# Routing a mixture of experts by token group: the first group's slots inside the output stage, the second's among the shared tiles

**Profiler page.** How to read it: one execution, slowest core, us unless ns; L and a number is a source line. 1 busy time by engine, 2 the same in 40 slices (tenths; PEclk the granted TensorE clock), 3 DMA queues, 4 the chain that set the end, 5 groups by cost and what they waited for, 6 DMA issues and landing times. The chain is left out here.

```text
span 1739.7 us, 27499 instructions
## 1 busy us (share of the span) xinstructions
PE 1494.4 (86%) x8921; PEld 996.4 (57%) x8921; DVE 1014.1 (58%) x1799; ACT 743.8 (43%) x1770; POOL 321.9 (19%) x399
## 2 busy tenths in 40 slices
PE   6999999999986485679999999994968858999993
PEld 5677777777765243234444444442336747888882
DVE  6546445455442478657777667663405555667776
ACT  3512421421410343046766756763744423455543
POOL 3100100100101243000000000000006647504336
PEclk9999999999988788579999999997989869999997
DMA  4000100100101375643534423473035503535424
GB/s 136 25 25 1 48 24 0 48 24 0 49 1 43 98 257 165 159 121 69 101 77 87 95 67 80 94 243 72 14 111 171 179 18 122 170 105 159 147 91 137
DMA packets 119471, 158.06 MB, mean 91 GB/s; under 512 B 14348, under 2 KB 92556, under 8 KB 116284
## 3 DMA queue, kind: packets, MB, share of 16 engines
q1 hardware_dynamic: 113212, 139.77, 27.9%
q0 software_dynamic: 6144, 16.79, 3.1%
HBM read 89.97 MB, written 66.06 MB: 90 GB/s over the span
## 5 line engine op out<-in xcount | busy, mean ns | idle before, releaser
L1050 DVE TENSOR_REDUCE sm_mx<-sm_psMax 128x2 f32<-128x1024 f32 (+3 forms) x384 | 354.3, 954 | 191.0 <-PE sm_psMax L1137 96.2
L1103 ACT ACTIVATE pt<-sm_psS 128x512 f32<-128x512 f32 (+3 forms) x768 | 328.1, 494 | 205.0 <-PE sm_psS L1195 163.7
L1192 PE MATMUL sm_psS<-sm_qs,sm_ks 99*128 99x512 bf16 (+3 forms) x768 | 215.8, 334 | 42.2 <-DMA sm_qs<-sm_mt 35.5
L1137 PE MATMUL sm_psMax<-sm_ks,sm_qs 96*128 96x512 bf16 (+3 forms) x768 | 218.2, 348 | 26.1 <-DMA sm_vp<-v_rows 20.6
L1192 PEld LDWEIGHTS sm_psS<-sm_qs,sm_ks 99*128 99x128 bf16 x768 | 69.4, 98 | 215.1 <-ACT pt L1103 133.0
L1178 PE MATMUL sm_psO<-pt,sm_vp 128*32 128x512 f32 (+3 forms) x1536 | 164.2, 500 | 3.2 <-ACT sm_yb L1089 2.3
L1137 PEld LDWEIGHTS sm_psMax<-sm_ks,sm_qs 96*128 96x128 bf16 x768 | 73.4, 102 | 84.0 <-issue 27.1
L463 PE MATMUL psX<-xs,kf 128*128 128x257 f32 x512 | 116.0, 380 | 0.0
L515 PE MATMUL psX<-kx,qf 128*128 128x256 f32 x512 | 115.9, 389 | 0.0
L515 PEld LDWEIGHTS psX<-kx,qf 128*128 128x128 f32 x512 | 100.2, 197 | 14.8
L1140 PE MATMUL sm_psMax<-sm_mask,sm_ident 128*128 128x128 bf16 x512 | 108.5, 230 | 0.0
(11 more groups left out here) (254 smaller groups left out, 2832.7 us busy)
## 6 DMA issues: line engine op xcount, KB each, us to landing
x_slots<-sm_clear SPq DMA_DIRECT2D x2, 4864.0 KB, 24.4
ex_xg<-x_slots SPq DMA_DIRECT2D x76, 128.0 KB, 2.1
y_slots<-ex_y_rows SPq DMA_DIRECT2D x76, 128.0 KB
v_rows<-lp_vs SPq DMA_DIRECT2D x4, 2048.0 KB, 10.9
sm_vp<-v_rows SPq DMA_DIRECT2D x16, 512.0 KB
y_cols<-sm_yb SPq DMA_DIRECT2D x32, 256.0 KB, 2.4
rt_yT<-y_cols SPq DMA_DIRECT2D x8, 1024.0 KB, 7.0
k_parts<-lp_part SPq DMA_DIRECT2D x24, 256.0 KB, 2.4
```

The source lines that it names most:

```text
L1050: dve.tensor_reduce(mx[par][:, part, i, 2 * jj:2 * jj + 2], psA[u % 2][:, :, 0:w], AX.X, ALU.max).then_inc(max_used, 1)
L1103: nc.scalar.activation(pt[:, k % 3, j, 0:n], psB[(k * GH + j) % 3][:, 0:n], ACT.Exp).then_inc(e_ready, 1)
L1137: last = pe.matmul(psA[u % 2][:, a, 0:w], q[0:QK_ROWS, j, i * P:(i + 1) * P], kk[0:QK_ROWS, j, part * HALF:part * HALF + w], start=True, s ...
L1192: done = pe.matmul(psB[(k * GH + j) % 3][:, 0:n], ks[g][:, j, i * P:(i + 1) * P], qs[g][:, j, q0:q0 + n], start=True, stop=not diagonal)
```

**Old kernel.**

| what | us |
|---|---|
| median of three runs (1741.78 to 1742.89) | 1742.63 |
| the profiled execution's own time | 1741.4 |
| its span in the profile | 1739.7 |
| TensorE (PE) busy | 1494.4 |
| VectorE (DVE) busy | 1014.1 |
| ScalarE (ACT) busy | 743.8 |
| GpSimd (POOL) busy | 321.9 |

**Task.**

```python
def rmsnorm(x, w):
    norm = jnp.sqrt(jnp.mean(x * x, axis=-1, keepdims=True)) + EPS
    return x / norm * w
...
def moe(xn, Wg_s, Wu_s, Wd_s, Wg_r, Wu_r, Wd_r, W_router, routing_bias):
    xt = xn.reshape(B * S, H)
    shared = silu(xt @ Wg_s) * (xt @ Wu_s) @ Wd_s
    logits = xt @ W_router + routing_bias
    probs = jax.nn.sigmoid(logits)
    scores, idx = jax.lax.top_k(probs, TOPK)
    scores = scores / jnp.sum(scores, axis=-1, keepdims=True)
    wts = jnp.sum(jax.nn.one_hot(idx, ER, dtype=xt.dtype) * scores[..., None], axis=1)
    g = jnp.einsum('th,ehi->tei', xt, Wg_r)
    u = jnp.einsum('th,ehi->tei', xt, Wu_r)
    hmid = silu(g) * u
    combined = jnp.einsum('tei,eih,te->th', hmid, Wd_r, wts)
    return (shared + combined).reshape(B, S, H)
x = x + mla(rmsnorm(x, w_ln1), ...)
x = x + moe(rmsnorm(x, w_ln2), ...)
...
x = _layernorm(x + _L0_ffn_ref(x, ...))
```

**Patch.** The routing becomes a function of its own that works on one group at a time, with its own constants and scratch tiles; its steps are called from both stages. The first group's steps run in blocks 4 and 5 of the output stage, the second group's in the first seven iterations of the experts' loop. The two groups' scatters stay at the start of GpSimd's program of the experts. To free a PSUM bank for the second group's ranks, the down product has one buffer in place of two. The residual rows of x1 are loaded straight into the rows of `acc`, a block earlier, and not into a tile that the sum has to free. ScalarE's copies of the last expert's weights no longer come after the sigmoid.

```diff
+def routing(nc, ctx, logit, xn_all, sw, idx, tile_e, slots_dram):
...
+    def shares(act, g):
+        s, n = cols(g)
+        act.wait_ge(l_used, GROUP_COLS[g][1] // TT)
+        if g >= 1:
+            act.wait_ge(idx_ready, g)
+        nc.scalar.activation(prob[:, 0:n, :], logit[:, s, :], ACT.Sigmoid).then_inc(p_ready, 1)
+
+    def best(dve, n, top, hot):
+        then(dve, dve.tensor_reduce(top[:, 0:n], prob[:, 0:n, :], AX.X, ALU.max))
+        then(dve, dve.tensor_tensor(tie[:, 0:n, :], prob[:, 0:n, :], wide(top, n), ALU.is_equal))
+        then(dve, dve.tensor_tensor(tie[:, 0:n, :], tie[:, 0:n, :], rank[:, 0:n, :], ALU.mult))
+        then(dve, dve.tensor_reduce(pick[:, 0:n], tie[:, 0:n, :], AX.X, ALU.max))
+        then(dve, dve.tensor_tensor(hot[:, 0:n, :], tie[:, 0:n, :], wide(pick, n), ALU.is_equal))
...
+    def ranks(pe, g, psR):
...
+        pe.wait_ge(map_ready, g + 1)
+        pe.matmul(psR[:, 384:384 + GT], ones[:], tri[:, 0:GT], start=True, stop=True, skip_group_check=True)
+        pe.matmul(psR[:, 256:256 + ER], ones[:], count[:], start=True, stop=True, skip_group_check=True)
...
+        last.then_inc(rank_ready, 1)
...
+    def slots(dve, g):
...
+        dve.tensor_copy(idx[:, :, s], slot[:, :, 0:n]).then_inc(idx_ready, 1)
...
+    def scatter(pool, g, first, last):
+
+        lo, hi = GROUP_COLS[g]
+        if first == 0:
+            pool.wait_ge(idx_ready, g + 1)
+        for n in range(first, last):
+            s, k = lo + n // TOPK, n % TOPK
+            pool.indirect_dma_start(slots_dram[g], bass.IndirectOffsetOnAxis(ap=idx[:, k, s:s + 1], axis=0),
+                                    xn_all[:, s, :], None).then_inc(scattered[g], DMA)
...
 def output_and_router(...)
...
             for t in range(NBLK):
                 if t + 2 < NBLK:
                     load_y(t + 2)
-                if t + 1 < NBLK:
-                    sp.wait_ge(sum_ready, t + 1)
-                    sp.dma_start(x1b[:], rows(x1, t + 1)).then_inc(x1_in, DMA)
+                if 1 <= t and t + 1 < NBLK:
+                    sp.wait_ge(x1_in[(t + 1) % 2], (t + 1) // 2 * DMA)
+                    sp.dma_start(acc[:, (t + 1) * TT:(t + 2) * TT, :], rows(x1, t + 1)).then_inc(x1_in[(t + 1) % 2], DMA)
...
+                if t == ROUTE_AT:
+                    route.shares(act, 0)
                 second(t, t * 4 + (2 if last else 4))
-                if t < NBLK - 1:
-                    high(t)
-            act.wait_ge(l_used, NBLK)
-            nc.scalar.activation(prob, logit[:], ACT.Sigmoid).then_inc(p_ready, 1)
-            high(NE - 1)
+                high(t)
...
                 norm(t)
+                if t == ROUTE_AT:
+                    route.top_first(dve, 0)
+                    route.top_second(dve, 0)
+                    route.counts(dve, 0)
+                if t == ROUTE_AT + 1:
+                    route.bases(dve, 0, psR)
+                    route.slots(dve, 0)
+                    route.tile_map(dve, 0, psR)
             logits(NBLK - 1)
-
-            steps = [0]
...
 def experts(...)
...
-        psD = [ps(f"psD{i}") for i in range(2)]
+        psD, psR = ps("psD"), ps("psR")
...
             for g, (lo, hi) in enumerate(GROUP_COLS):
...
+                route.scatter(pool, g, 0, TOPK * (hi - lo))
...
+            route.shares(act, 1)
             x_high(0)
             x_high(1)
...
+                if k == 0:
+                    route.top_first(dve, 1)
+                elif k == 1:
+                    route.top_second(dve, 1)
+                elif k == 2:
+                    route.counts(dve, 1)
+                elif k == 4:
+                    route.bases(dve, 1, psR)
+                elif k == 5:
+                    route.slots(dve, 1)
+                elif k == 6:
+                    route.tile_map(dve, 1, psR)
...
                 pe.wait_ge(h_lo_ready, n + 1)
-                if n >= 2:
-                    pe.wait_ge(d_used, n - 1)
+                if n >= 1:
+                    pe.wait_ge(d_used, n)
...
+                if k == 3:
+                    route.ranks(pe, 1, psR)
```

More of the change, by code:

```diff
@@ L1266, with sb, sem, then @@
 ROUND = float(1 << 23)
+EARLY_COLS = GROUP_COLS[0][1]
+ROUTE_AT = EARLY_COLS // TT
+Routing = namedtuple("Routing", "constants shares top_first top_second counts ranks bases slots tile_map l_used scattered scatter")
+def routing(nc, ctx, logit, xn_all, sw, idx, tile_e, slots_dram):
+    def sb(name, shape, dt=F32):
+        return ctx.enter_context(nc.sbuf_tensor("ro_" + name, shape, dt))
+    def sem(name):
+        return ctx.enter_context(nc.semaphore("ro_" + name))
+    GC = max(hi - lo for lo, hi in GROUP_COLS)
+    GT = max(GROUP_TILES)
+    rank = sb("rank", [P, GC, ER])
+    prob, tie, hot1, hot2 = (sb(n, [P, GC, ER]) for n in ("prob", "tie", "hot1", "hot2"))
+    top1, top2, pick, total = (sb(n, [P, GC]) for n in ("top1", "top2", "pick", "total"))
+    both = sb("both", [P, GC, ER], BF16)
+    count = sb("count", [P, ER], BF16)
+    n_tiles, base, ends = (sb(n, [P, ER]) for n in ("n_tiles", "base", "ends"))
+    lower, below = sb("lower", [P, ER, ER]), sb("below", [P, ER, ER])
+    slot = sb("slot", [P, TOPK, GC])
+    past, tile_f = sb("past", [1, GT, ER]), sb("tile_f", [1, GT])
+    tri, ones = sb("tri", [P, P], BF16), sb("ones", [P, P], BF16)
+    const_ready, p_ready, chain, map_ready, rank_ready, idx_ready = (sem(n) for n in (
+        "const_ready", "prob_ready", "step", "map_ready", "rank_ready", "idx_ready"))
+    l_used = sem("logits_ready")
+    scattered = [sem(f"scattered{g}") for g in range(NG2)]
+    steps = [0]
+    def then(dve, ins):
+        steps[0] += 1
+        ins.then_inc(chain, 1)
+        dve.wait_ge(chain, steps[0])
+    def cols(g):
+        lo, hi = GROUP_COLS[g]
+        return slice(lo, hi), hi - lo
+    def wide(v, n):
+        return v[:, 0:n].unsqueeze(2).broadcast_to([P, n, ER])
+    def constants(pool):
+        for e in range(ER):
+            pool.memset(rank[:, :, e], float(ER - e)).then_inc(const_ready, 1)
+        pool.memset(tri[:], 1.0).then_inc(const_ready, 1)
+        pool.memset(ones[:], 1.0).then_inc(const_ready, 1)
+        pool.memset(below[:], 1.0).then_inc(const_ready, 1)
+        pool.wait_ge(const_ready, 3 + ER)
+        pool.affine_select(out=tri[:], in_=tri[:], compare_op=ALU.is_gt, fill=0.0, base=0,
+                           pattern=[[1, P]], channel_multiplier=-1).then_inc(const_ready, 1)
+        pool.affine_select(out=below[:], in_=below[:], compare_op=ALU.is_gt, fill=0.0, base=0,
+                           pattern=[[1, ER], [-1, ER]], channel_multiplier=0).then_inc(const_ready, 1)
+    def shares(act, g):
[10 more added lines that the diff above has]
+        then(dve, dve.tensor_tensor(hot[:, 0:n, :], tie[:, 0:n, :], wide(pick, n), ALU.is_equal))
+    def top_first(dve, g):
+        s, n = cols(g)
+        if g == 0:
+            dve.wait_ge(const_ready, 5 + ER)
+        dve.wait_ge(p_ready, g + 1)
+        best(dve, n, top1, hot1)
+        then(dve, dve.scalar_tensor_tensor(prob[:, 0:n, :], hot1[:, 0:n, :], -2.0, prob[:, 0:n, :], ALU.mult, ALU.add))
+    def top_second(dve, g):
+        s, n = cols(g)
+        best(dve, n, top2, hot2)
+    def counts(dve, g):
+        s, n = cols(g)
+        then(dve, dve.tensor_tensor(both[:, 0:n, :], hot1[:, 0:n, :], hot2[:, 0:n, :], ALU.add))
+        then(dve, dve.tensor_reduce(n_tiles[:], both[:, 0:n, :].rearrange("p s e -> p e s"), AX.X, ALU.add))
+        then(dve, dve.tensor_tensor(total[:, 0:n], top1[:, 0:n], top2[:, 0:n], ALU.add))
+        dve.tensor_copy(count[:], n_tiles[:]).then_inc(map_ready, 1)
+        then(dve, dve.reciprocal(total[:, 0:n], total[:, 0:n]))
+        dve.tensor_tensor(sw[:, 0, s], top1[:, 0:n], total[:, 0:n], ALU.mult)
+        then(dve, dve.tensor_tensor(sw[:, 1, s], top2[:, 0:n], total[:, 0:n], ALU.mult))
+    def ranks(pe, g, psR):
+        s, n = cols(g)
+        if g == 0:
+            pe.wait_ge(const_ready, 5 + ER)
+        pe.wait_ge(map_ready, g + 1)
+        pe.matmul(psR[:, 384:384 + GT], ones[:], tri[:, 0:GT], start=True, stop=True, skip_group_check=True)
+        pe.matmul(psR[:, 256:256 + ER], ones[:], count[:], start=True, stop=True, skip_group_check=True)
+        pe.matmul(psR[:, 0:n * ER], tri[:], both[:, 0:n, :].rearrange("p s e -> p (s e)"), start=True, stop=False,
+                  skip_group_check=True)
+        for i in range(n - 1):
+            m = n - 1 - i
+            last = pe.matmul(psR[:, (i + 1) * ER:n * ER], ones[:], both[:, i, :].unsqueeze(1).broadcast_to([P, m, ER]),
+                             start=False, stop=i == n - 2, skip_group_check=True)
+        last.then_inc(rank_ready, 1)
+    def bases(dve, g, psR):
+        s, n = cols(g)
+        dve.wait_ge(rank_ready, g + 1)
+        then(dve, dve.tensor_scalar(n_tiles[:], psR[:, 256:256 + ER], 1.0 / P, 63.5 / P, ALU.mult, ALU.add))
+        then(dve, dve.tensor_scalar(n_tiles[:], n_tiles[:], ROUND, -ROUND, ALU.add, ALU.add))
```

(108 more changed lines are left out.)

**Predicted.** It took VectorE's serial routing chain to bound the output stage's end, and GpSimd's scatters the experts' shared tiles. 1742.6 - 15.5 + 0.5 = 1727.6 us; predicted 1727.5 us, 8 times in 10 between 1722.5 and 1733.

**Effect.** The kernel now needs 0.59% less time.

The changed kernel took 1733.77 us (median of five, 1731.21 to 1734.32), the kernel before 1742.89 us beside it. The ratio is 0.9941, 95% interval 0.9928 to 0.9953: faster by about 10 us, between 8 and 12.5. The forecast was 15 us, and the median lies 0.8 us above the upper end of its range; the ratio, applied to the 1742.63 us that the forecast started from, gives about 1732 us, just inside it. The ratios of the experiments are to 22 executions of the kernel before that ran beside them (1741.01 to 1749.38 us); one more, of 2667.85 us at a granted clock of 0.73, is in none of the ratios.

A forecast was written before the change was run, and what follows sets the result against it.

The forecast's parts named there:

- The seam between the output stage and the experts: End of the output stage: routing chain leaves, GpSimd's split of the last expert's weights ends it near 1409; 15.5 us go.
- The output stage: Blocks of the output stage: the first group's routing, roughly 9 us, runs where VectorE mostly waits for TensorE; 0 to 2 us lost.
- The x1 loads: Output stage: earlier loads of x1 give back about the 0 to 2 us lost there.
- Among the shared tiles: Experts' shared tiles: the second group's 9 us mostly fall into gaps and 5.4 us of slack; first routed tile unmoved.
- One buffer for the down product: Routed tiles: eviction ends 0.72 us before the next down product, pace kept; strongest counter-case 0.25 us per tile, 19 us, about 1746.
- The sum: Whole kernel: 1742.6 less 15.5 at the seam plus 0.5 paid back, 1727.6 us.

**Why the prediction was right about the gain and wrong about its size.**

**The seam between the output stage and the experts: right.** The forecast took the routing chain off the end of the output stage and put GpSimd's split of the last expert's weights into a high and a low part at its end, for 15.5 us. The stretch from the last output projection to the experts' start fell from 34.48 to 18.09 us, by 16.4. This is the main cause of the faster kernel. With the second group's routing put back at the end of the output stage, that stretch took 27.72 us and the kernel 1741.77 us, a ratio of 0.9996 to the kernel before: 9.6 us of the 16.4 are the second group's chain. By the timed runs that is nearly all of the net gain, by the profiled stretches 8.3 of 11.3 us.

**The output stage: wrong, and this is the step that failed.** The forecast had the first group's share of the chain cost 0 to 2 us between the blocks, in gaps where VectorE waits for TensorE, and had the earlier loads of x1 give about that back. The output stage lost 4.84 us (94.45 us from the first to the last output projection, against 89.61), and the loads gave nothing that shows. The gaps were there, but GpSimd works in them: while it subtracts the weights' high part from the weights to get the low one, operations of VectorE that meet it stand still until it ends. Three that take 0.17 us alone took 2.05, 1.19 and 2.00 us, 4.7 us too much in all. With those subtractions left out the stretch between the projections took 90.31 us; in the kernel before, leaving them out changed nothing (89.37 us against 89.61, ratio of the whole kernel 1.0002). With the subtractions only moved behind the routing, the three were short again and the stretch took 91.17 us. So the collision is the main cause of the loss, and the forecast, which had no term for it, took the gaps for free.

Behind its longer waits TensorE also ran slower. From block 4's projection to the last its mean granted clock was 0.85 in the changed kernel, and 0.89 both before and with the subtractions left out; TensorE was busy there 35.1 us with them and 33.2 without, for the same work. What the lower clock adds to the stretch was not separated.

The warning stood in the trace of the kernel before, in the very chain that was to be moved (timeline, 1385 to 1425 us; GpSimd is POOL, VectorE DVE), and was read over:

```profile
1409.44 2.34 POOL L1394 TENSOR_TENSOR gate_up_lo<-rt_w_raw,gate_up_hi 128x1024 fp32r<-128x1024 f32 x1 [6.88 <-ACT gate_up_hi L1435]
1409.63 2.40 DVE L1516 TENSOR_TENSOR rt_yn<-rt_yn,rt_pick 128x224 f32<-128x224 f32 x1
1411.74 1.41 POOL L1396 TENSOR_TENSOR down_parts<-rt_w_raw,down_parts 128x512 fp32r<-128x512 f32 x1
1412.06 1.33 DVE L1518 SCALAR_TENSOR_TENSOR rt_yn<-rt_yn 128x224 f32<-128x224 f32 x1
...
1415.12 0.39 DVE L1516 TENSOR_TENSOR rt_yn<-rt_yn,rt_pick 128x224 f32<-128x224 f32 x1
```

The same operation (L1516) takes 2.40 us beside GpSimd and 0.39 us without it. The move carried the collision along, from a place with one pair of subtractions to two blocks with a pair in each.

The Trainium skill, "SBUF — State Buffer", section "Who interferes with whom", says that VectorE and GpSimd share one pair of SBUF ports under an exclusive lock: a VectorE instruction with two SBUF inputs, or a copy, cast or `tensor_scalar` in a two-port mode, fully blocks while a GpSimd instruction that reads SBUF holds it, and a `tensor_reduce` never does on this chip. This case's traces agree: those that stood still were two-input operations, a cast and a `tensor_scalar` (the trace doesn't show the mode of the last two); a reduction beside a subtraction kept its 0.27 us, and the four residual sums of a block, with one input from PSUM, took 1.43 us beside a subtraction and 1.42 without.

**The x1 loads: wrong, but small.** The forecast let them give back up to 2 us. The lengths of the first four blocks, which lie ahead of the routing, are 11.50, 13.16, 13.24 and 12.86 us after against 11.50, 13.10, 13.24 and 12.88 before. In the whole stage VectorE waited for the rows 17.6 us in four waits before and 13.8 us in three after; in the two blocks after the routing's steps the stall covers such a wait. No run changes the loads alone.

**Among the shared tiles: right.** The second group's chain was to fall into gaps and into the 5.4 us that TensorE waits for the scattered rows. TensorE's twelfth down product there came 40.67 us after the stage's start, 37.43 before; the wait for the scattered rows shrank from 5.4 to 3.0 us, and the stage as a whole took 314.84 us against 314.57. The first routed tile was to come neither earlier nor later against the stage's start; it came 0.9 us later (46.20 us, 45.33 before). GpSimd issues scatters there and subtracts nothing, and the longest excess of an operation of the chain is 0.17 us (a `tensor_scalar`, 0.34 us).

**One buffer for the down product: right for the routed tiles.** A routed tile's eviction ends 0.73 us before the next down product, as forecast (0.72), and from one down product to the next it is 2.53 us as before. The forecast left out the shared tiles: there TensorE waits 3.0 us for the eviction, in five waits, where it waited for none before. 2.5 us of that lie in three of the last four tiles, and GpSimd's gathers are issued for 9 us more after the last of these (1708.51 and 1717.99 us), so this is off the path that ends the kernel. No run puts the second buffer back.

**The sum.** 15.5 us forecast at the seam and 16.4 found; 0.5 us forecast for all that is paid back and 5.1 us found (4.8 between the blocks, 0.3 among the experts). The 0.9 us more at the seam made up for a part of the miss by luck. In the profiled stretches that makes 11.3 us, in the timed runs about 10 (8 to 12.5), where 15 were forecast.

**What to carry to other kernels.**

Before moving a chain of small VectorE operations into a gap, look at what GpSimd does in that gap, and look for operations in the chain that take several times their usual time beside it (here 2.40 us in place of 0.39): a gap of VectorE is free only if GpSimd does nothing there that holds VectorE's operations up. A chain of dependent small operations costs more by its count than by its size: without their stalls, the whole routing took 9.7 us for 16 columns and 13.7 for 32, so splitting it into groups pays only if the parts leave the path. And look where the gain comes from: here the second group's half, hidden under work that waits for scatters anyway, carried most of it (with that half back at the end of the output stage the kernel took 1741.77 us).

**What the runs showed of the hardware that was not expected.**

VectorE's wait for GpSimd is no idle time in the profile. It is counted as the operation's own duration (2.05 us busy, 0.0 idle before, for 16 elements a partition), so the table of waits doesn't name it; it shows in the durations, where the same line takes 2.05 us with GpSimd's subtraction beside it and 0.17 without.

The stretch ahead of the output stage holds the same program in all six profiled runs, and their first output projections came at times 5.6 us apart (1301.03 to 1306.59 us), as much as the effect in question. The mean granted clock of the six was 0.919 to 0.927. Where that spread comes from was not tried.
